# Spreading the preparation of an attention row over two bodies instead of one

## The chip, the cores and the metric

The kernel runs on one core of a Trainium2 chip. The metric is device time in microseconds (us) for one execution. Engines: PE (matrix products and transposes), DVE (vector engine), ACT (scalar engine), POOL (GpSimd) and SP, which issues DMAs. Every engine works through its own list of instructions in order; they meet only through semaphores.

## The reference, cut to what matters

A block of gated cross-attention (self-attention and attention over a context of 1601 rows, both with 8 groups of 2 heads of 128) is followed by a gated layer of experts. The change touches the attention alone:

```python
ln_out = _ln(hidden_states, ln_w, ln_b)
q = _fp8_linear_pertensor(ln_out, wq, wq_scale, q_in_scale).reshape(b, s, g, hpg, d)
q = _ln(q, qln_w, qln_b)
...
v = _fp8_linear_pertensor(ln_out, wv, wv_scale, v_in_scale).reshape(b, s, g, d)
core = _gqa(q, k, v).reshape(b, s, nh * d)
qx = _fp8_linear_pertensor(ln_out, wqx, wqx_scale, qx_in_scale).reshape(b, s, g, hpg, d)
...
kvx = jnp.einsum('bsi,oi->bso', cond, w_kv_x)
kx, vx = jnp.split(kvx, 2, axis=-1)
kx = _ln(kx.reshape(b, sc, g, d), kxln_w, kxln_b)
xout = _gqa(qx, kx, vx).reshape(b, s, nh * d)
cat = jnp.concatenate([core, xout], axis=-1)
catq = _div_clamp_fp8(cat, proj_smooth)
```

There are 8 batch entries `b` with 256 tokens each. One pair of entry and group, 64 in all, is called a row here.

## The kernel before

**Bodies and steps.** Attention runs as 64 bodies, one for each row (entry b, group g), and each has 15 steps k: two for the self-attention's key tiles and thirteen for the context's. In a step PE makes the scores of tile k + 2 (three products of 512 columns), does the jobs that a table gives to the step, and then adds tile k's values, `pv(k)` (twelve products). ACT takes two exponentials of each score tile (`p_f` in f32, `p_hi` in f16). The difference `p_lo` is DVE's for even tiles (`low`, L972) and POOL's for odd ones (L1112).

**Jobs.** Beside its own attention a body prepares the next row. The 25 jobs of this preparation and `OT` pass one after another through two PSUM slots of `work`: PE fills a slot, ACT and DVE empty it, and a job needs the slot of the job before the last. `SP0`, `SP1` project a tile of tokens to queries, key and value (16 products); `KV0` to `KV6` project two context tiles each to key and value (12 products; `KV6` one tile, 6 products); `ST` and `KT` turn normalised queries and keys by transposes; `MS` and `MX` make score products of which DVE takes only the maxima; `NS` and `NC` bring the negated maxima into the queries; `OT` turns the rounded output of the row before. Once an entry, `XA0`, `XA1` turn the quantised tokens and `PJ0`, `PJ1` make the output projection (32 products each). `STEP_JOBS` (L62) is the table.

**Normalisation.** DVE gathers statistics with bn_stats as projections come out (L867, L876). `norms` (L921) then makes mean and reciprocal deviation in a chain of 17 small operations (helper lines L152 to L174), each waiting for the last; it runs twice a row, first for the self part and context tiles 0 to 7, then for tiles 8 to 12. Inside the first chain `bend` (L947) makes eight products of 128 columns. ACT then scales the self part (L706, ten instructions, within job `KV6`), and POOL the keys (L1123), with `key_terms` (L1084 to L1090) before.

**Outputs.** `take_outputs` (L981 to L985) divides the sums in PSUM and writes `yo`, once for the self part (step 2) and once for the context part (at the end of a body). Its last instruction frees the PSUM sums (`o_free`): `pv(2)` waits for the first, and the next body's `pv(0)` for the second. `round_outputs` (L796 to L799) then prepares the rounding of `yo`, which POOL continues (L1065, L1069).

**Loops.** The program runs body 0 of an entry, body 1, a loop of two passes over bodies 2 to 5, then 6 and 7. Body 6 carries the work on the next entry's tokens and context, body 1 the normalisation of the tokens, body 0 the output projection.

Of the kernel before, what the change touches and what calls it, by code (L numbers as in the profile page):

```python
# [18 lines left out]
ALU = mybir.AluOpType  # L19
# [9 lines left out]
P = 128  # L29
# [32 lines left out]
STEP_JOBS = {0: ["SP0", "KV0"], 1: ["SP1", "KV1"], 2: ["KV2", "KV3"], 3: ["KV4", "KV5"], 4: ["KV6", "OT"], 5: ["ST0"],  # L62
             6: ["ST1", "KT0"], 7: ["MS0"], 8: ["MS1", "KT1"], 9: ["MX0", "MX1"], 10: ["NS", "MX2", "MX3"],
             11: ["MX4"], 12: ["MX5", "MX6"], 13: ["MX7"], 14: ["NC"]}
ROUND_JOBS = {12: ["XA0"], 13: ["XA1"]}
OUTPUT_JOBS = {5: ["PJ0"], 6: ["PJ1"]}
PREP_JOBS = 25
ROW_JOBS = G * (PREP_JOBS + 1) + 4
KV_TILES = [(2 * j, 2) for j in range(CT // 2)] + [(CT - 1, 1)]
# [9 lines left out]
def body_jobs(attend, prep, ot, phase_a, pj):  # L79

    steps = []
    for k in range(NT):
        names = [n for n in STEP_JOBS.get(k, []) if (ot if n == "OT" else prep)]
        if phase_a:
            names += ROUND_JOBS.get(k, [])
        if pj:
            names += OUTPUT_JOBS.get(k, [])
        steps.append(names)
    return steps
# [25 lines left out]
def plan(engine, fori):  # L115

    every = PREP_JOBS + 1
    engine.body(-1, G - 1, Jobs(0, 0), attend=False, phase_a=True, new_row=True, ot=False)
    at = PREP_JOBS + 2
    engine.body(0, 0, Jobs(0, at), ot=False)
    at += PREP_JOBS

    def rest(b, last):

        half = b * (ROW_JOBS // 2)  # L130
        engine.body(b, 1, Jobs(half, at))
        with fori(0, 2) as i:
            engine.body(b, i * 2 + 2, Jobs(half + i * every, at + every), parity=0, pair=i + 1)
            engine.body(b, i * 2 + 3, Jobs(half + i * every, at + 2 * every), parity=1, pair=i + 1)
        engine.body(b, 6, Jobs(half, at + 5 * every), phase_a=not last)
        engine.body(b, 7, Jobs(half, at + 6 * every + (0 if last else 2)), prep=not last, new_row=not last)
        return half, at + 7 * every + (0 if last else 2)

    with fori(0, B - 1) as b:
        half, n = rest(b, False)  # L140
        engine.body(b + 1, 0, Jobs(half, n), pj=True)
    half, n = rest(B - 1, True)
    engine.tail(B - 1, Jobs(half, n - PREP_JOBS))
# [34 lines left out]
def attention_block(nc, a, x1_dram, inv_smooth, slots, w_split):  # L178

    with ExitStack() as ctx:  # L180
# [203 lines left out]
        ctx_in = sb("ctx_in", [P, SC], F32)  # L384
# [97 lines left out]
        PIECE_HI_STEP, PIECE_LO_STEP = 11, 12  # L482
        CTX_HI_STEPS, CTX_LO_STEPS = (6, 10), (7, 11)
# [7 lines left out]
        def parity_of(g, parity):  # L491
            return g % 2 if parity is None else parity

        class Body:


            def index(self, b, g, parity, pair):
                self.b, self.g = b, g
                self.at = b * G + g if not isinstance(b, int) or b >= 0 else None
                self.pr = b * G + g + 1 if self.at is not None else 0  # L500
                self.ap = parity_of(g, parity)
                self.pp = 1 - self.ap
                self.pair = b * (G // 2) + (g // 2 if pair is None else pair)


        def order(steps, attend, phase_a):

            if attend or not phase_a:
                return steps
            return [sum(ROUND_JOBS.values(), [])] + [[n for n in names if n[:2] != "XA"] for names in steps]  # L510

        class PE(Body):
# [8 lines left out]
            def job(self, name, jobs):  # L521
# [10 lines left out]
                elif kind == "SP":  # L532
                    if j == 0 and self.new_row:
                        pe.wait_ge(*self.seen["XA1"])
                    for to, n, t, at in ((0, QW, 0, 0), (QW, D, 1, QW), (512, QW, 3, EW), (512 + QW, D, 2, EW + QW)):
                        for i in range(2 * CK):
                            src = (xq_hi, xq_lo)[i % 2]
                            last = nc.tensor.matmul(w[:, to:to + n], src[:, t, i // 2, j * P:(j + 1) * P],
                                                    w_self[:, i // 2, bass.ds(self.wg * (2 * EW) + at, n)],
                                                    start=(i == 0), stop=(i == 2 * CK - 1))  # L540
                elif kind == "KV":
                    pe.wait_ge(ctx_split, (self.row + 1) * CK)
                    t0, n = KV_TILES[j]
                    for t in range(t0, t0 + n):
                        r = rows_of(t)
                        o = w[0:r, (t - t0) * 2 * D:(t - t0 + 1) * 2 * D]
                        for i in range(3 * CK):
                            c, part = i // 3, i % 3
                            last = nc.tensor.matmul(o, (ctx_hi, ctx_hi, ctx_lo)[part][:, c, t * P:t * P + r],  # L549
                                                    (wkv_hi, wkv_lo, wkv_hi)[part][:, c, bass.ds(self.wg * 2 * D, 2 * D)],  # L550
# [12 lines left out]
                elif kind == "MX":  # L563
                    if j == 0:
                        pe.wait_ge(kxT_hi_done, self.pr * 2 + 2)
# [78 lines left out]
            def body(self, b, g, jobs, attend=True, prep=True, ot=True, phase_a=False, new_row=False, pj=False, parity=None, pair=None):  # L644
                self.index(b, g, parity, pair)
                self.row = b + 1 if new_row else b
                self.new_row = new_row
                self.wg = 0 if new_row else g + 1
                self.ot = self.at
                self.nc_job = jobs.back(1)  # L650
                steps = order(body_jobs(attend, prep, ot, phase_a, pj), attend, phase_a)
                for k, names in enumerate(steps):
                    if attend and k + LEAD < NT:
                        self.scores(k + LEAD)
                    if prep and k + LEAD >= NT and len(steps) == NT:
# [5 lines left out]
                if not attend:  # L661
                    for k in range(LEAD):
                        self.scores(k, 1)
# [7 lines left out]
        class ACTE(Body):  # L671
# [3 lines left out]
            def job(self, name, jobs):  # L675
                act, w, pp = self.act, work[:, jobs.slot(), :], self.pp
                j = int(name[2:]) if name[2:] else 0
                kind = name[:2]
                free = slot_free[jobs.slot()]
# [8 lines left out]
                elif kind == "SP":  # L688
                    nc.scalar.activation(raw_self[:, j, :].rearrange("p (s n) -> p s n", n=EW),
                                         w.rearrange("p (s n) -> p s n", n=512)[:, :, 0:EW], ACT.Copy)  # L690
                    nc.scalar.activation(v_hi[:, pp, j, 0:D], w[:, 512 + QW:512 + EW], ACT.Copy, scale=col("wv_s"))\
                        .then_inc(vself_hi_done, 1)
                elif kind == "KV":
# [4 lines left out]
                    nc.scalar.activation(v_hi[0:r, pp, ST + t0:ST + t0 + n, 0:D], o[:, :, D:2 * D], ACT.Copy).then_inc(kv_evac, 1)  # L698
                    if j == len(KV_TILES) - 1:

                        act.wait_ge(norm_bias_done, self.pr + 1)
                        for st in range(ST):
                            for i, s in enumerate(SLICES):
                                o = raw_self[:, st, s + 1:s + D]
                                src = bent[:, st, i, 1:D] if i < 4 else o
                                last = nc.scalar.activation(o, src, ACT.Identity, bias=norm_bias[:, st, i:i + 1],  # L706
                                                            scale=rstd[:, st * 5 + i:st * 5 + i + 1])
                            last.then_inc(self_norm[st], 1)
# [19 lines left out]
            def split_ctx(self, c):  # L728

                self.act.wait_ge(ctx_loaded, self.b * (16 * CK) + 16 * (CK + c + 1))  # L730
                nc.scalar.activation(ctx_hi[:, c, :], ctx_in[:], ACT.Copy).then_inc(ctx_hi_done, 1)
# [18 lines left out]
            def body(self, b, g, jobs, attend=True, prep=True, ot=True, phase_a=False, new_row=False, pj=False, parity=None, pair=None):  # L750
                self.index(b, g, parity, pair)
                self.cat_g = G - 1 if pj else g - 1
                steps = order(body_jobs(attend, prep, ot, phase_a, pj), attend, phase_a)
                if not attend:
                    for c in range(CK):
                        self.split_ctx(c)
                for k, names in enumerate(steps):
                    if attend and k + 1 < NT:
                        self.exp(k + 1)
                    if attend and prep and k + 1 == NT:  # L760
# [1125 lines left out]
```

## Time and profile before

| | |
|---|---|
| time, median of 3 runs | 3754.91 us (3748.84 to 3758.67) |
| the profiled execution | 3757.57 us |
| its span, first to last instruction | 3755.8 us |
| mean granted TensorE clock | 0.925 |
| busy share PE, DVE, ACT, POOL | 79%, 78%, 57%, 35% |

A matmul's busy time holds the latency of its end, so matmuls that follow each other overlap by about 0.16 us; work is best read from the distance between starts. Five of the eight bodies of an entry (2, 3, 4, 5 and 7) look the same in every slice of the trace and are called plain here. The first value product of the first body starts at 170.75 us after the first instruction, and the last one of the last body ends at 3487.39 us. What follows is the last output projection and the experts.

### The profile page before, as it was taken

What the parts mean: (1) busy time and instruction counts of PE and PEld (TensorE: products, weight loads), DVE (VectorE), ACT (ScalarE), POOL (GpSimd) and SP (SyncE); (2) the same over time, 40 slices, a digit from 0 to 9 for tenths busy, and PEclk for the clock granted to TensorE, in tenths of its full rate; (3) what the DMA queues carried; (4) which work ended last, traced back from release to release, by engine and by line L of the source; (5) the groups of instructions that cost most, each with busy time, mean ns of one, the idle gap of its engine ahead of it and who ended that gap; (6) DMA issues with size and microseconds to landing.
All of it is one profiled execution on the core that took longest, in us unless ns stands there. A gap on an engine that the chain in (4) does not pass through costs nothing. (4 is left out here: it accounts for less than half of the span.)

```text
span 3755.8 us, 83200 instructions
## 1 busy us (share of the span) xinstructions
PE 2982.4 (79%) x27075; PEld 2203.7 (59%) x27075; DVE 2933.3 (78%) x8509; ACT 2131.0 (57%) x4696; POOL 1314.2 (35%) x1445
## 2 busy tenths in 40 slices
PE   0578878788878878788878878787888878888677
PEld 0356656565656656565656656565656656666444
DVE  6688887888878887888878887888878887877523
ACT  0356655566656665566646655566656665666222
POOL 2133343334323343334423343334423343333222
PEclk9899989998999999998999999999989989998889
DMA  5000001000000001000000001000000000000512
GB/s 192 29 16 17 8 25 34 16 15 18 19 29 14 13 25 34 15 12 22 19 25 15 15 25 34 12 13 24 19 26 18 12 25 22 17 17 14 182 57 76
DMA packets 81320, 114.90 MB, mean 31 GB/s; under 512 B 7328, under 2 KB 67616, under 8 KB 80160
## 3 DMA queue, kind: packets, MB, share of 16 engines
q1 hardware_dynamic: 79392, 105.86, 8.9%
q8 instruction: 199, 3.26, 0.4%
q0 software_dynamic: 1536, 4.20, 0.3%
q14 instruction: 193, 1.58, 0.1%
HBM read 83.54 MB, written 26.49 MB: 29 GB/s over the span
## 5 line engine op out<-in xcount | busy, mean ns | idle before, releaser
L1112 POOL TENSOR_TENSOR p_lo<-p_f,p_hi 128x512 f16<-128x512 f32 x448 | 529.3, 1181 | 1619.0 <-ACT p_hi L748 1617.9
L639 PE MATMUL o_ps<-v_hi,p_hi 128*128 128x129 f16 (+1 forms) x3840 | 757.8, 231 | 4.9 <-DVE yo L985 3.7
L641 PE MATMUL o_ps<-v_hi,p_lo 128*128 128x129 f16 (+1 forms) x3840 | 756.0, 231 | 0.0
L640 PE MATMUL o_ps<-v_lo,p_hi 128*128 128x128 f16 (+1 forms) x3840 | 754.9, 230 | 0.0
L747 ACT ACTIVATE p_f<-score 128x512 f32<-128x512 f32 (+1 forms) x960 | 572.0, 596 | 201.0 <-PE score L620 184.7
L748 ACT ACTIVATE p_hi<-score 128x512 f16<-128x512 f32 (+1 forms) x960 | 577.0, 601 | 0.0
L903 DVE TENSOR_REDUCE mx<-work 128x1 f32<-128x802 f32 x512 | 488.8, 986 | 48.5 <-PE work L569 46.7
L549 PE MATMUL work<-wkv_hi,ctx_hi 128*128 128x256 f16 (+3 forms) x1664 | 458.2, 275 | 33.2 <-DVE v_lo L873 33.0
L549 PE MATMUL work<-wkv_lo,ctx_hi 128*128 128x256 f16 (+3 forms) x1664 | 456.1, 274 | 0.0
L549 PE MATMUL work<-wkv_hi,ctx_lo 128*128 128x256 f16 (+3 forms) x1664 | 455.7, 274 | 0.0
L639 PEld LDWEIGHTS o_ps<-v_hi,p_hi 128*128 128x128 f16 (+1 forms) x3840 | 398.7, 104 | 44.0 <-DVE yo L985 4.7
L640 PEld LDWEIGHTS o_ps<-v_lo,p_hi 128*128 128x128 f16 (+1 forms) x3840 | 397.9, 104 | 32.2 <-issue 2.3
L972 DVE TENSOR_TENSOR p_lo<-p_f,p_hi 128x512 f16<-128x512 f32 (+1 forms) x512 | 370.9, 724 | 51.5 <-ACT p_hi L748 43.5
L641 PEld LDWEIGHTS o_ps<-v_hi,p_lo 128*128 128x128 f16 (+1 forms) x3840 | 397.3, 103 | 0.0
L618 PE MATMUL score<-selfT_hi,kxT_hi 128*128 128x512 f16 (+1 forms) x832 | 337.6, 406 | 55.0 <-ACT p_hi L748 31.2
L697 ACT ACTIVATE raw_k<-work 128x256 f32<-128x256 f32 (+1 forms) x448 | 165.0, 368 | 312.7 <-PE work L549 312.7
L619 PE MATMUL score<-selfT_lo,kxT_hi 128*128 128x512 f16 (+1 forms) x832 | 334.5, 402 | 0.0
L620 PE MATMUL score<-selfT_hi,kxT_lo 128*128 128x512 f16 (+1 forms) x832 | 331.8, 399 | 0.0
L569 PE MATMUL work<-kxT_hi,selfT_hi 128*128 128x401 f16 x1024 | 247.0, 348 | 72.4 <-DVE mx L903 48.7
L706 ACT ACTIVATE raw_self<-bent,norm_bias,rstd 128x127 f32<-128x127 f32 x512 | 209.5, 480 | 140.3 <-DVE norm_bias L958 140.3
L1065 POOL TENSOR_TENSOR q_sum<-yo,q_mag 128x1024 f32<-128x1024 bf16 x64 | 160.0, 2501 | 313.4 <-DVE q_mag L799 313.4
L549 PEld LDWEIGHTS work<-wkv_hi,ctx_hi 128*128 128x128 f16 (+1 forms) x1664 | 165.3, 99 | 95.2 <-DVE v_lo L873 64.5
(256 smaller groups left out, 6669.3 us busy)
## 6 DMA issues: line engine op xcount, KB each, us to landing
smooth<-inv_smooth SPq DMA_DIRECT2D x64, 256.0 KB, 3.4
piece<-in_w_experts SPq DMA_DIRECT2D x64, 216.0 KB, 3.2
ctx_in<-in_ctxT SPq DMA_DIRECT2D x16, 800.5 KB, 4.8
w_split<-piece_hi SPq DMA_DIRECT2D x64, 108.0 KB, 2.6
w_split<-piece_lo SPq DMA_DIRECT2D x64, 108.0 KB, 3.0
w_stage<-in_w_self SPq DMA_DIRECT2D x8, 768.0 KB, 7.0
ew_hi<-w_split SPq DMA_DIRECT2D x1, 6048.0 KB, 26.4
ew_lo<-w_split SPq DMA_DIRECT2D x1, 6048.0 KB, 42.4
```

The costliest lines, as they stand in the source:

```text
L549: last = nc.tensor.matmul(o, (ctx_hi, ctx_hi, ctx_lo)[part][:, c, t * P:t * P + r], (wkv_hi, wkv_lo, wkv_hi)[part][:, c, bass.ds(self.wg * ...
L618: nc.tensor.matmul(o, k_hi, q_hi, start=True, stop=False)
L619: nc.tensor.matmul(o, k_hi, q_lo, start=False, stop=False)
L620: nc.tensor.matmul(o, k_lo, q_hi, start=False, stop=True).then_inc(scores_done, 1)
L639: nc.tensor.matmul(o, ph, v_hi[0:r, ap, k, :], start=first and j in (0, 3), stop=False, skip_group_check=True)
L640: nc.tensor.matmul(o[:, 0:D], ph, v_lo[0:r, ap, k, :], start=False, stop=False, skip_group_check=True)
L641: last = nc.tensor.matmul(o, pl, v_hi[0:r, ap, k, :], start=False, stop=final, skip_group_check=True)
L747: nc.scalar.activation(p_f[0:r, k % RING, :], s, ACT.Exp, scale=SCALE)
L748: nc.scalar.activation(p_hi[0:r, k % RING, :], s, ACT.Exp, scale=SCALE).then_inc(exp_done, 1)
L903: nc.vector.tensor_reduce(mx[:, j % 2, 4 + j // 2:5 + j // 2], spans, AX_XY, ALU.max).then_inc(free, 1)
L972: nc.vector.tensor_tensor(p_lo[0:r, k % RING, :], p_f[0:r, k % RING, :], p_hi[0:r, k % RING, :], ALU.subtract)\
L1112: nc.gpsimd.tensor_tensor(p_lo[0:r, m % RING, :], p_f[0:r, m % RING, :], p_hi[0:r, m % RING, :], ALU.subtract).then_inc(plo_pool, 1)
```

## The change

Each body now does two halves of preparation for two different rows. Its projections (`SP0`, `SP1`, `KV0` to `KV5`) are for the row after the next, and their values are written into the buffers of the row that is being attended, in tiles whose value products have been issued. The rest (`KV6`, turning, maxima) is for the next row. The table gives nearly every step one projection and one other job, and `MX` with an even number stands where only the first key tile is there:

```diff
-STEP_JOBS = {0: ["SP0", "KV0"], 1: ["SP1", "KV1"], 2: ["KV2", "KV3"], 3: ["KV4", "KV5"], 4: ["KV6", "OT"], 5: ["ST0"],
...
+STEP_JOBS = {0: ["KV6"], 1: ["ST0"], 2: ["ST1"], 3: ["KT0", "MS0"], 4: ["KT1", "KV0"], 5: ["SP0", "MX0"], 6: ["KV1", "MS1"],
+             7: ["SP1", "MX2"], 8: ["KV2", "MX4"], 9: ["NS", "OT", "MX6"], 10: ["KV3", "MX1"], 11: ["MX3", "MX5"],
+             12: ["KV4", "MX7"], 13: ["NC"], 14: ["KV5"]}
+PROJECT_JOBS = ("SP0", "SP1", "KV0", "KV1", "KV2", "KV3", "KV4", "KV5")
...
-OUTPUT_JOBS = {5: ["PJ0"], 6: ["PJ1"]}
+OUTPUT_JOBS = {11: ["PJ0"], 13: ["PJ1"]}
...
+            def kv_home(self, j):
+
+                return (self.pr, self.pp) if j == len(KV_TILES) - 1 else (self.pq, self.ap)
```

ACT's scaling of the self part leaves `KV6` and stands at the ends of steps 12 and 13, one token tile each, with a bias that DVE makes for each tile alone. The context is loaded and split in two parts by columns, in bodies 5 and 6, and the work on the next entry's tokens moves from body 6 to body 5:

```diff
+            def scale_self(self, st):
+
+                self.act.wait_ge(norm_bias_done, self.pq * ST + (st + 1))
...
-        CTX_HI_STEPS, CTX_LO_STEPS = (6, 10), (7, 11)
+        CTX_STEPS = {G - 3: (0, 9, 13), G - 2: (1, 4, 6)}
+        SCALE_STEPS = (12, 13)
...
+                    if proj and k in SCALE_STEPS:
+                        self.scale_self(SCALE_STEPS.index(k))
```

The two chains of statistics are cut differently. The first, over the self part alone, is spread over steps 7 to 11 with the bends; the second, over all 13 context tiles, runs as a whole in `KV6`, now in step 0. `round_outputs` goes ahead of the jobs of step 0. POOL scales both key tiles in step 2 and makes `key_terms` in step 12:

```diff
-        NORM_JOBS = (3, 4)
+        SELF_CHAIN = {8: 4, 9: 4, 10: 4, 11: 99}
...
-                lo, hi = ((0, 10 + KT_TILES[0][1]), (10 + KT_TILES[0][1], 10 + CT))[half]
+                lo, hi = ((0, 10), (10, 10 + CT))[half]
...
+                    if k == 0 and attend and ot:
+                        self.round_outputs(self.at - 1)
+                    if attend and k % 2 == 1:
+                        self.low(k + 1)
...
-        NORM_TILES = {4: KT_TILES[0], 6: KT_TILES[1]}
+        NORM_STEP, KEY_STEP = 2, 12
...
-                    if attend and ot and k == 2:
+                    if attend and ot and k == 4:
                         self.round_difference(ro[:], self.at - 1, ro_sum, ro_done)
```

The program starts with a body of projections alone and one with all of the preparation, both without attention; the last body but one projects nothing and the last prepares nothing. The inner loop over bodies 2 to 5 is written out.

On DVE, at the start of a body, before: from `low(2)` over `SP1` and `KV1` to the first `take_outputs` (`o_ps` are the sums of the value products, `v_lo` the low half of a value tile).

```order
L971 ISA
L972 TENSOR_TENSOR p_lo<-p_f,p_hi 128x512
L863 REGISTER_ALU
L864 SCALAR_TENSOR_TENSOR v_lo<-work,cols,v_hi 128x128
L867 BN_STATS stats<-raw_self 128x6 x5
L871 REGISTER_ALU
L873 TENSOR_TENSOR v_lo<-work,v_hi 128x256
L876 BN_STATS stats<-raw_k 128x6 x2
L981 RECIPROCAL o_rinv<-o_ps 128x3
L982 RECIPROCAL o_rinv<-o_ps 128x1
L983 ISA
L985 SCALAR_TENSOR_TENSOR yo<-o_ps,o_rinv,smooth 128x128 x4
```

There is no chain ahead of these outputs; it comes after them. On DVE now, in step 0: the rounding of `yo`, job `KV6`, and the first operation of the chain of context statistics (`st_a`).

```order
L803 TENSOR_SCALAR yo<-yo 128x1024
L804 TENSOR_SCALAR q_mag<-yo 128x1024
L806 TENSOR_SCALAR q_mag<-q_mag 128x1024
L882 REGISTER_ALU
L884 TENSOR_TENSOR v_lo<-work,v_hi 65x128
L887 BN_STATS stats<-raw_k 65x6
L936 REGISTER_ALU
L177 TENSOR_TENSOR st_a<-stats 128x13
```

The rest of the chain follows without another job between. On DVE now, the end of that chain, then `low(2)`, `ST0` (`selfT_lo`) and the first outputs.

```order
L164 SCALAR_TENSOR_TENSOR st_c<-st_c,st_d 128x13
L936 REGISTER_ALU
L165 SCALAR_TENSOR_TENSOR rstd<-st_c,rstd 128x13
L936 REGISTER_ALU
L978 REGISTER_ALU
L979 TENSOR_TENSOR p_lo<-p_f,p_hi 128x512
L894 TENSOR_TENSOR selfT_lo<-work,selfT_hi 128x128
L896 SCALAR_TENSOR_TENSOR selfT_lo<-work,shift,selfT_hi 128x2x128 x2
L988 RECIPROCAL o_rinv<-o_ps 128x3
L989 RECIPROCAL o_rinv<-o_ps 128x1
L992 SCALAR_TENSOR_TENSOR yo<-o_ps,o_rinv,smooth 128x128 x4
L894 TENSOR_TENSOR selfT_lo<-work,selfT_hi 128x128
```

The whole chain moved ahead of the first outputs. On ACT before, at the end of a body: exponentials of the last tile (65 rows) and of the next row's first tiles, and `NC`'s copy (`selfT_lo`).

```order
L747 ACTIVATE p_f<-score 65x512
L748 ACTIVATE p_hi<-score 65x512
L744 ISA
L747 ACTIVATE p_f<-score 128x512
L748 ACTIVATE p_hi<-score 128x512
L681 REGISTER_ALU
L722 ACTIVATE selfT_lo<-work 1x512
```

On ACT now, the same place: `KV4`'s copies, the scaling of one token tile (L729), the last tile's exponentials, `NC`'s copy, the second scaling, and the next row's first exponential.

```order
L702 ACTIVATE raw_k<-work 128x256
L703 ACTIVATE v_hi<-work 128x2x128
L725 ISA
L729 ACTIVATE raw_self<-bent,norm_bias,rstd 128x127 x4
L729 ACTIVATE raw_self<-raw_self,norm_bias,rstd 128x127
L751 REGISTER_ALU
L754 ACTIVATE p_f<-score 65x512
L755 ACTIVATE p_hi<-score 65x512
L686 REGISTER_ALU
L717 ACTIVATE selfT_lo<-work 1x512
L725 REGISTER_ALU
L729 ACTIVATE raw_self<-bent,norm_bias,rstd 128x127 x4
```

The two scalings and `KV4` moved in among the last exponentials; the next row's first exponential and `KV5` follow them.

## Rows read from the trace of the kernel before

**Rows 1.** Windows: length, busy of PE, PEld, DVE, ACT, POOL; clock, DMA share, GB/s

```profile
747.77:795.42 47.65, 41.08 (x397) 30.83 (x395) 39.55 (x120) 31.54 (x70) 17.78 (x20) 0.96 0.05 17
...
581.31:641.22 59.91, 49.02 (x460) 37.72 (x458) 40.72 (x123) 31.64 (x70) 17.78 (x20) 0.94 0.16 51
641.22:700.19 58.97, 43.45 (x397) 31.45 (x394) 54.30 (x167) 31.40 (x70) 18.61 (x20) 0.94 0.01 2
...
890.57:956.98 66.41, 50.25 (x413) 35.98 (x411) 56.37 (x137) 36.96 (x80) 29.91 (x24) 0.82 0.08 24
```

**Rows 2.** Waits of PE in the plain body at 747.77: total, times, longest

```profile
PE work L586 <- DVE v_lo L873: 3.0, 1, 3.0
```

**Rows 3.** Timeline of PE, same body: start, duration, line, tiles

```profile
748.45 0.38 PE L618 MATMUL score<-selfT_hi,kxT_hi 128*128 128x512 f16 x1
...
749.10 0.27 PE L538 MATMUL work<-w_self,xq_hi 128*128 x1
...
750.43 0.27 PE L549 MATMUL work<-wkv_hi,ctx_hi 128*128 x1
...
751.74 0.22 PE L639 MATMUL o_ps<-v_hi,p_hi 128*128 128x129 f16 x1
...
752.42 0.38 PE L618 MATMUL score<-selfT_hi,kxT_hi 128*128 128x512 f16 x1
...
771.67 0.71 PE L556 MATMUL work<-ident,raw_self 128*128 128x128 f32 x5
```

**Rows 4.** Timeline of DVE, same body

```profile
749.72 0.41 DVE L796 TENSOR_SCALAR yo<-yo 128x1024 bf16<-128x1024 bf16 x1
...
750.98 0.68 DVE L972 TENSOR_TENSOR p_lo<-p_f,p_hi 128x512 f16<-128x512 f32 x1
...
761.86 0.88 DVE L156 SCALAR_TENSOR_TENSOR rstd<-st_c,rstd 128x18 f32<-128x18 f32 x1
...
765.75 0.27 DVE L873 TENSOR_TENSOR v_lo<-work,v_hi 65x128 f16<-65x128 f32 x1
...
766.25 1.74 DVE L168 TENSOR_TENSOR st_a<-stats 128x5 f32<-128x5 f32 x1
767.91 0.15 DVE L169 TENSOR_TENSOR st_b<-stats 128x5 f32<-128x5 f32 x1
...
770.80 0.17 DVE L156 SCALAR_TENSOR_TENSOR rstd<-st_c,rstd 128x5 f32<-128x5 f32 x1 [0.20 <-DVE st_c L155]
771.09 0.69 DVE L972 TENSOR_TENSOR p_lo<-p_f,p_hi 128x512 f16<-128x512 f32 x1
...
772.08 0.87 DVE L890 SCALAR_TENSOR_TENSOR selfT_lo<-work,shift,selfT_hi 128x256 f16<-128x256 f32 x2
...
792.10 0.18 DVE L981 RECIPROCAL o_rinv<-o_ps 128x3 f32<-128x3 f32 x1 [0.73 <-PE o_ps L641]
...
792.38 1.12 DVE L985 SCALAR_TENSOR_TENSOR yo<-o_ps,o_rinv,smooth 128x128 bf16<-128x128 f32 x4
```

**Rows 5.** Timeline of POOL, same body

```profile
751.14 2.51 POOL L1065 TENSOR_TENSOR q_sum<-yo,q_mag 128x1024 f32<-128x1024 bf16 x1 [4.63 <-DVE q_mag L799]
...
761.55 1.15 POOL L1112 TENSOR_TENSOR p_lo<-p_f,p_hi 128x512 f16<-128x512 f32 x1 [4.66 <-ACT p_hi L748]
...
766.08 1.88 POOL L1123 TENSOR_TENSOR raw_k<-raw_k,rstd 128x1016 f32<-128x1016 f32 x1
```

**Rows 6.** Timeline of ACT, same body

```profile
758.53 0.38 ACT L697 ACTIVATE raw_k<-work 128x256 f32<-128x256 f32 x1 [1.00 <-PE work L549]
...
765.14 1.65 ACT L706 ACTIVATE raw_self<-bent,norm_bias,rstd 128x127 f32<-128x127 f32 x4 [2.21 <-DVE norm_bias L958]
...
775.13 0.59 ACT L747 ACTIVATE p_f<-score 128x512 f32<-128x512 f32 x1
775.61 0.60 ACT L748 ACTIVATE p_hi<-score 128x512 f16<-128x512 f32 x1
...
791.31 0.59 ACT L722 ACTIVATE selfT_lo<-work 1x512 f16<-1x512 f32 x1 [1.60 <-PE work L580]
```

More of the change, by code:

```diff
@@ L88, in body_jobs @@
         steps.append(names)
+    if phase_a and not attend:
+        steps[0] = sum(ROUND_JOBS.values(), []) + steps[0]
     return steps
@@ L130, in rest @@
         half = b * (ROW_JOBS // 2)
[L131 to L137, printed above, removed]
+        n = at
+        for g in range(1, G):
+            proj, prep, phase_a = not (last and g >= G - 2), not (last and g == G - 1), not last and g == G - 3
+            engine.body(b, g, Jobs(half, n), prep=prep, proj=proj, phase_a=phase_a)
+            n += len(sum(body_jobs(True, prep, proj, True, phase_a, False), []))
+        return half, n
     with fori(0, B - 1) as b:
@@ L142, in plan @@
     half, n = rest(B - 1, True)
[L143 removed]
+    engine.tail(B - 1, Jobs(half, n))
 NEWTON = 3
@@ L697, in job @@
                     nc.scalar.activation(raw_k[0:r, t0:t0 + n, :], o[:, :, 0:D], ACT.Copy)
[L698 to L708, printed above, removed]
+                    nc.scalar.activation(v_hi[0:r, vp, ST + t0:ST + t0 + n, 0:D], o[:, :, D:2 * D], ACT.Copy).then_inc(kv_evac, 1)
                 elif kind == "ST":
@@ L748, in exp, with body @@
                 nc.scalar.activation(p_hi[0:r, k % RING, :], s, ACT.Exp, scale=SCALE).then_inc(exp_done, 1)
[L750 to L751 removed]
+            def body(self, b, g, jobs, attend=True, prep=True, proj=True, ot=True, phase_a=False, pj=False):
+                self.index(b, g)
                 self.cat_g = G - 1 if pj else g - 1
[L753 to L756, printed above, removed]
+                steps = body_jobs(attend, prep, proj, ot, phase_a, pj)
+                if phase_a and not attend:
+                    for part in range(len(CTX_PARTS)):
+                        self.split_ctx(part)
                 for k, names in enumerate(steps):
@@ L877, in job @@
                     if j == len(KV_TILES) - 1:
-                        for _ in self.norms(last, 1):
+                        for _ in self.norms(last, row, 1):
                             pass
-                    if t0 + n == KT_TILES[0][1]:
-                        self.chain = self.norm_self(last)
-                    if j in NORM_JOBS:
-                        for _ in range(8):
-                            next(self.chain, None)
                 elif kind == "ST":
```

253 lines of the change are left out of this document (133 added, 120 removed).

## The prediction

> **What bounds the kernel now.** I read the windows first, one for each body of an entry [rows 1]. A plain body, of which an entry has five, takes 47.65 us; PE is busy for 41.08 of it and DVE for 39.55. Neither fills it, so a body is set by how the two wait for each other, and 6.57 us of PE's time are idle. The list of waits says where: 3.0 us in one piece ahead of `OT` [rows 2], while DVE is in the first chain of statistics and the value job behind it; the other six waits of that list are 0.4 to 0.7 each. The granted clock of 0.96 means that PE also spends a piece of each body at the lower of its two levels; that piece follows the long wait and costs about 1.8 us, inside the 41.08. The special bodies are longer: 59.91 with the output projection, 58.97 with the normalisation of tokens, 66.41 with tokens and context of the next entry.
>
> The timelines then give the durations. PE issues scores in 0.65 us (748.45 to 749.10), `SP` in 1.33, a two-tile `KV` in 1.31 (750.43 to 751.74), a tile's value products in 0.68 (751.74 to 752.42); `ST` is 0.71 less the 0.16 that overlaps the next, 0.55 [rows 3].
>
> **The change, part by part.** PE's work in a plain body is the same jobs and products, so I carry its 41.1 us over, the piece at the lower clock with it (it may grow: the body of 66.41, with more idle, shows 0.82 [rows 1]), and ask where PE is idle now. DVE gains two small bias operations, 0.2 us.
>
> *The head of a body.* The clock starts where DVE ends the second outputs and so frees `pv(0)`. From there to the first outputs, which free `pv(2)`, DVE now has, in this order [rows 4]: the rounding, 1.26 us (749.72 to 750.98); `KV6`, 0.50 (765.75 to 766.25); the chain, 3.06 from its second operation (767.91) to its end (770.97); `low(2)` and `ST0`, 1.86 (771.09 to 772.95); the outputs, 1.40 (792.10 to 793.50). That is 8.1 us. PE has to fill it with two tiles of values (1.36), two of scores (1.30) and `ST0`, `ST1` (1.10): 3.8 us. Before, it had `SP0`, `SP1` and three `KV` jobs as well. So at least 4.3 us of PE are idle.
>
> To this come stalls of DVE that the trace shows. A small chain operation that meets a POOL operation in flight lasts until that one ends: L168 took 1.74 us where its neighbour took 0.15, ending with POOL's scaling of keys; L156 took 0.88 instead of 0.17, ending with a `p_lo` of POOL [rows 4, 5]. In the new order POOL starts `q_sum`, 2.51 us [rows 5], when the rounding ends at 1.3 us and runs to 3.8; the chain is ready at 1.8 and waits 2.0. The next `p_lo` of POOL (tile 3) becomes ready at some 4.2 us, two exponential pairs (1.08 each [rows 6]) and `ST0`'s copy after `pv(0)`, and so falls inside the chain: between 0 and 1.16, and I take the 0.7 of the L156 row. The head is then 10.8 us against 3.8 of work: 7.0 idle. Its bounds are 4.3 (no stall) and 9.4 (the whole `p_lo`, and `low(2)` losing the race against POOL's scaling of keys, 1.88, that starts on the same signal).
>
> *The middle, steps 3 to 12.* One projection and one reduction or turn per step suit two slots well: while ACT and DVE empty a projection, PE has a reduction, values and scores to issue. But `KT1` waits for `KT0`'s slot, and `MS1`, `MX4`, `MX5` and `KV4` for a maximum that DVE takes after `bn_stats` or bends. Walked through with the same durations these are 0.3 to 0.6 us each, 2.0 in all. Bounds: 0, and the 6.57 that a body waits in all today.
>
> *The tail, steps 12 to 14.* From the end of `KV4`'s products ACT now has in one line [rows 6]: two copies, 0.7; scaling, 2.0 (1.65 for four, and a fifth); the last tile's exponentials, 1.08; `NC`'s copy, 0.5; the second scaling, 2.0; the next row's exponentials, 1.08; `KV5`'s copies, 0.7. That is 8.1, or 7.6 where their ends overlap. Then DVE takes `KV5` (0.7) and the outputs (1.4) before `pv(0)` may run: 9.7 us. PE's work there is `MX7` (0.3), three tiles of values (2.0) and of scores (2.0), `NC` (0.2), `KV5` (1.3), `KV6` (0.65): 6.5. Idle: 3.2, of which 3.0 beyond the overlap of ends. Bounds: 0 (ACT runs ahead) to 4.5 (the bias comes 1.3 late from step 11).
>
> *Plain body:* 41.1 + 7.0 + 2.0 + 3.0 = 53.1 us, 5.45 more than now. What leaves is the 6.57 of waits; the late one in their place is the head.
>
> *Special bodies.* They cost 12.3, 11.3 and 18.8 us above a plain one [rows 1]. A body with more idle takes more in. The output products are 3.5 us each (32 at `KV`'s pace); the first, in step 11, delays `KV4` and the scalings behind it in full, the second lies half in ACT's tail: 5.3 instead of 12.3. Tokens bring DVE 14.75 us (54.30 less 39.55) into steps 5 to 14, where some 8 of its new idle (53.1 less 39.8) lie: 6.5 instead of 11.3. The next entry's work (DVE 16.8, POOL 12.1) is spread over two bodies: about 11 instead of 18.8. Together 20 less an entry, 7 times: 140. Each of the three could lie anywhere from 0 to its present cost.
>
> *Ends.* One more body of preparation at the start, eight projections of about 2 us: 15 later. The last body but one has no projections: 4 saved.
>
> *Sum.* 62 bodies x 5.45 = 338; less 140; plus 11: 209 us. On the profiled execution's 3757.6 this is 3967; the median of the runs is 2.7 below it, so **3964**.
>
> **A rule against this change.** On the two rows above the trace alone says that DVE waits. The Trainium skill, page "SBUF — State Buffer", section "Who interferes with whom", says that a DVE instruction with two SBUF inputs contends with a GpSimd instruction that reads SBUF, and that whoever issues first holds the port for the whole instruction. The 1.74 us and 0.88 us rows agree with it. By the rule every such meeting costs, the bends' and the race of `low(2)` too; what that gives is the third rival below.
>
> **Rivals.**
> - *PE is kept fed.* With maxima no longer bunched in steps 9 to 13 the middle and tail have no idle, and POOL's operations slip past the chain: 41.1 + 4.3 = 45.4, 2.25 less than now; 62 x 2.25 + 140 - 11 = 269 less: 3486. It decides for faster as soon as a plain body has under 8.6 us idle (62 x 2.08 = 129). For it: DVE's load without the two stalls is 37.5 us (39.55 less 2.3, plus the new 0.2) and evenly spread, and today's 3.0 us wait disappears. Against: 4.3 at the head are certain from rows, and ACT's line in the tail has no slack.
> - *Slower by little.* No stall by POOL at the head (4.3 idle), the rest as forecast: 50.4, 62 x 2.75 - 129 = 41 more, 3796.
> - *Every meeting with POOL costs.* The whole `p_lo` at the head (0.5 more), `low(2)` behind the scaling of keys (1.9), two `p_lo` of POOL on the bends in steps 9 to 11 (0.9 each): 4.2 more, 57.3; 62 x 9.65 - 129 = 469 more, 4224. For it: L168 and L156. Against: DVE and POOL get the same signal ahead of `low(2)`, and no row shows POOL going first.
>
> **How the numbers follow.** Forecast (3860 to 4100): 0.46. Slower by little (3770 to 3860): 0.23. Every meeting costs (above 4100): 0.12. PE kept fed (below 3744): 0.14. Idle near 8.6, no difference: 0.05. A measurement tells 0.3%, 11 us, from no change. So slower 0.81, same 0.05, faster 0.14. The range 3750 to 4140 leaves out the faster cases and about half of the third rival, some 2 in 10; the forecast's own is 3860 to 4100.
>
> **What would show it.** In a plain body after: an idle stretch of PE of 5 to 8 us ahead of `pv(2)`, released by the first outputs' `yo`; `st_a` of the long chain lasting about 2 us, ending with `q_sum`; ACT without a gap from `KV4` to `KV5`, with PE waiting for the second outputs; a plain body of 50 us or more; special bodies that exceed a plain one by less than now. I am wrong if `pv(2)` follows `ST1` within 3 us, or if a plain body is under 49.7.

## The result and the profile after

The changed kernel takes 4337.6 us (median of 4 runs, 4334.6 to 4338.2) against 3754.1: 1.155 of the time before, interval 1.154 to 1.157. The forecast was 3964. The direction was right, the size was not: 583 us more instead of 209, and outside the range.

The windows of the changed kernel, as in [rows 1]: a plain body first, then the bodies with the output projection, with the tokens, and the two that share the next entry's work. The columns are the stretch, its length, each engine's busy time with its count of instructions, the granted clock, DMA.

```profile
866.22:924.44 58.22, 42.22 (x394) 30.87 (x395) 43.18 (x123) 31.01 (x71) 17.92 (x20) 0.91 0.05 13
668.98:739.96 70.98, 51.56 (x458) 38.29 (x459) 45.31 (x127) 29.97 (x67) 17.15 (x20) 0.90 0.13 42
739.96:808.08 68.12, 47.50 (x395) 33.63 (x394) 53.34 (x166) 32.45 (x74) 19.84 (x21) 0.88 0.01 3
982.65:1052.23 69.58, 45.61 (x410) 32.73 (x411) 54.92 (x138) 35.37 (x80) 26.50 (x24) 0.86 0.06 16
1052.23:1110.14 57.91, 44.03 (x394) 32.06 (x395) 44.77 (x124) 32.38 (x71) 17.93 (x20) 0.90 0.07 22
```

A plain body grew from 47.65 to 58.22 us, with PE 1.1 us busier and 16.0 us idle instead of 6.6. The special bodies stand above it by 12.8, 9.9, 11.4 and nothing; before it was 12.3, 11.3 and 18.8.

Where PE's 16.0 idle us are, the list of its waits in the plain body says (engine and line that waited, what released it, us in total, times, the longest), in answer to [rows 2]. The first row's second wait, of 1.35 us, is the one ahead of `pv(0)`.

```profile
PE o_ps L649 <- DVE yo L992: 9.7, 2, 8.4
PE work L559 <- DVE mx L909: 1.9, 1, 1.9
PE work L579 <- DVE mx L909: 1.4, 2, 0.8
PE work L590 <- DVE mx_neg L974: 1.3, 1, 1.3
PE work L572 <- DVE kxT_lo L904: 0.7, 1, 0.7
PE work L584 <- DVE mx L909: 0.4, 1, 0.4
PE work L579 <- DVE v_lo L884: 0.3, 1, 0.3
PE score L628 <- ACT p_hi L755: 0.2, 1, 0.2
```

The 3.0 us ahead of `OT` are gone, as forecast. In their place stands one wait of 8.4 us ahead of `pv(2)`, and in the middle of the body 4.8 us, of which `KV4` (L559) alone has 1.9. DVE's timeline shows the 8.4 us, from the end of the rounding to the first outputs (start, duration, engine, line, operation, output and inputs; in brackets the idle time ahead):

```profile
867.04 0.43 DVE L806 TENSOR_SCALAR q_mag<-q_mag 128x1024 bf16<-128x1024 bf16 x1
...
867.90 1.82 DVE L177 TENSOR_TENSOR st_a<-stats 128x13 f32<-128x13 f32 x1
869.64 0.17 DVE L178 TENSOR_TENSOR st_b<-stats 128x13 f32<-128x13 f32 x1
...
870.43 1.12 DVE L183 TENSOR_TENSOR st_d<-st_d,eps_w 128x13 f32<-128x13 f32 x1
...
873.44 0.17 DVE L165 SCALAR_TENSOR_TENSOR rstd<-st_c,rstd 128x13 f32<-128x13 f32 x1
873.73 2.39 DVE L979 TENSOR_TENSOR p_lo<-p_f,p_hi 128x512 f16<-128x512 f32 x1
...
877.28 1.12 DVE L992 SCALAR_TENSOR_TENSOR yo<-o_ps,o_rinv,smooth 128x128 bf16<-128x128 f32 x4
...
884.09 1.23 DVE L904 TENSOR_TENSOR kxT_lo<-work,kxT_hi 128x1024 f16<-128x1024 f32 x1 [4.11 <-ACT kxT_hi L714]
```

and POOL's, in the same stretch:

```profile
867.55 2.13 POOL L1077 TENSOR_TENSOR q_sum<-yo,q_mag 128x1024 f32<-128x1024 bf16 x1 [1.49 <-DVE q_mag L806]
870.37 1.15 POOL L1124 TENSOR_TENSOR p_lo<-p_f,p_hi 128x512 f16<-128x512 f32 x1 [0.69 <-ACT p_hi L755]
873.69 1.89 POOL L1130 TENSOR_TENSOR raw_k<-raw_k,rstd 128x1016 f32<-128x1016 f32 x1 [2.17 <-DVE rstd L165]
```

Three instructions of DVE are long, and each ends within 0.55 us of the POOL instruction beside it: L177 at 869.72 with `q_sum` at 869.68, L183 at 871.55 with `p_lo` at 871.52, `low(2)` at 876.12 where the scaling of keys ended at 875.58. No semaphore stands between these pairs, so DVE and POOL meet here without one. The last is 2.39 us where the same operation takes 0.69 [rows 4]: DVE started 0.04 us after POOL.

The trace also has the other outcome of this race. In the first body of the run and in six bodies of the last entry DVE comes first, and POOL's scaling is the long one (2.39 instead of 1.89); the rows are of one of the six:

```profile
3789.35 0.69 DVE L979 TENSOR_TENSOR p_lo<-p_f,p_hi 128x512 f16<-128x512 f32 x1
```

```profile
3789.39 2.39 POOL L1130 TENSOR_TENSOR raw_k<-raw_k,rstd 128x1016 f32<-128x1016 f32 x1 [2.18 <-DVE rstd L165]
```

The five of the six that do all of a plain body's work take 55.3 to 56.1 us, with `pv(2)` at 10.5 us of the body instead of 12.3. In the other 56 bodies that prepare a row DVE loses. The seven stand outside the program's loop over the entries; whether that decides it is not shown.

What PE does behind the 8.4 us, in its timeline:

```profile
878.53 0.29 PE L649 MATMUL o_ps<-v_hi,p_hi 128*128 128x129 f16 x1 [8.39 <-DVE yo L992]
...
879.80 0.63 PE L628 MATMUL score<-selfT_hi,kxT_hi 128*128 128x512 f16 x1
...
881.08 1.91 PE L572 MATMUL work<-ident,raw_k 128*128 128x128 f32 x8
...
883.81 0.38 PE L628 MATMUL score<-selfT_hi,kxT_hi 128*128 128x512 f16 x1
```

A score product lasts 0.63 us at 879.8 and 0.38 at 883.8. The windows of the wait, of the work behind it and of what follows say why (columns as above):

```profile
872.85:878.50 5.65, 0.00 (x0) 0.00 (x0) 5.39 (x15) 0.00 (x0) 3.58 (x4) 0.50 0.00 0
878.53:883.00 4.47, 4.47 (x24) 3.58 (x25) 1.45 (x4) 0.00 (x0) 0.00 (x0) 0.50 0.02 4
883.10:893.00 9.90, 9.16 (x94) 6.99 (x92) 5.83 (x14) 6.73 (x13) 3.52 (x3) 1.00 0.00 2
```

The granted clock falls to its lower level, 1.2 GHz, while PE waits, and stays there for 4.5 us of work. `KT0` stands in this piece, ACT's copy behind `KT0`, and DVE waits 4.11 us for that copy.

The middle and tail: DVE in steps 9 to 11, and ACT from `KV4`'s copies on, which answer to [rows 4, 6].

```profile
905.28 1.12 DVE L950 SCALAR_TENSOR_TENSOR bent<-raw_self,mean,gain 128x128 f32<-128x128 f32 x1
...
909.34 0.93 DVE L163 TENSOR_TENSOR st_c<-rstd 128x10 f32<-128x10 f32 x1
...
911.53 0.69 DVE L979 TENSOR_TENSOR p_lo<-p_f,p_hi 128x512 f16<-128x512 f32 x1
912.14 1.88 DVE L909 TENSOR_REDUCE mx<-work 128x1 f32<-128x802 f32 x2
```

```profile
914.99 0.38 ACT L703 ACTIVATE v_hi<-work 128x256 f16<-128x256 f32 x1
915.25 1.63 ACT L729 ACTIVATE raw_self<-bent,norm_bias,rstd 128x127 f32<-128x127 f32 x4
...
918.12 0.57 ACT L717 ACTIVATE selfT_lo<-work 1x512 f16<-1x512 f32 x1
918.60 1.63 ACT L729 ACTIVATE raw_self<-bent,norm_bias,rstd 128x127 f32<-128x127 f32 x4
...
921.74 0.36 ACT L703 ACTIVATE v_hi<-work 128x256 f16<-128x256 f32 x1
```

ACT's line in the tail is as forecast, with no gap. DVE meets two more `p_lo` of POOL in the middle (0.35 becomes 1.12, 0.17 becomes 0.93):

```profile
905.06 1.19 POOL L1124 TENSOR_TENSOR p_lo<-p_f,p_hi 128x512 f16<-128x512 f32 x1 [5.15 <-ACT p_hi L755]
909.10 1.16 POOL L1124 TENSOR_TENSOR p_lo<-p_f,p_hi 128x512 f16<-128x512 f32 x1 [2.84 <-ACT p_hi L755]
```

The maxima of `MX3` and `MX5` stand behind them from 912.14; `KV4` waits for the first.

### The profile page after: what moved, and what is told of

The parts are those of the page before. It is cut to its first block and busy times, and to the rows that moved or that the text cites. A ratio compares the mean times of both kernels' runs of the same rounds, so it can differ in the third digit from the quotient of the medians.

```text
span 4335.5 us, 81872 instructions
## 1 busy us (share of the span) xinstructions
PE 3042.2 (70%) x27075; PEld 2196.9 (51%) x27075; DVE 3102.5 (72%) x8637; ACT 2107.4 (49%) x4696; POOL 1301.4 (30%) x1445
## 5 line engine op out<-in xcount | busy, mean ns | idle before, releaser
L979 DVE TENSOR_TENSOR p_lo<-p_f,p_hi 128x512 f16<-128x512 f32 (+1 forms) x512 | 450.2, 879 | 218.5 <-ACT p_hi L755 202.2
L754 ACT ACTIVATE p_f<-score 128x512 f32<-128x512 f32 (+1 forms) x960 | 571.3, 595 | 64.5 <-PE score L630 41.1
L559 PE MATMUL work<-wkv_hi,ctx_hi 128*128 128x256 f16 (+1 forms) x1664 | 468.7, 282 | 141.6 <-DVE mx L909 130.6
L559 PE MATMUL work<-wkv_hi,ctx_lo 128*128 128x256 f16 (+1 forms) x1664 | 467.2, 281 | 0.0
L559 PE MATMUL work<-wkv_lo,ctx_hi 128*128 128x256 f16 (+1 forms) x1664 | 466.9, 281 | 0.0
L714 ACT ACTIVATE kxT_hi<-work 128x1024 f16<-128x1024 f32 (+1 forms) x128 | 107.6, 840 | 694.7 <-PE work L572 694.7
L579 PE MATMUL work<-kxT_hi,selfT_hi 128*128 128x401 f16 x1024 | 268.6, 345 | 143.2 <-DVE mx L909 104.0
L904 DVE TENSOR_TENSOR kxT_lo<-work,kxT_hi 128x1024 f16<-128x1024 f32 (+1 forms) x128 | 127.2, 994 | 304.8 <-ACT kxT_hi L714 304.8
L559 PEld LDWEIGHTS work<-wkv_hi,ctx_hi 128*128 128x128 f16 (+1 forms) x1664 | 168.3, 101 | 264.3 <-DVE mx L909 157.3
```

Of the source, the lines that this page charges most:

```text
L754: nc.scalar.activation(p_f[0:r, k % RING, :], s, ACT.Exp, scale=SCALE)
L979: nc.vector.tensor_tensor(p_lo[0:r, k % RING, :], p_f[0:r, k % RING, :], p_hi[0:r, k % RING, :], ALU.subtract)\
```

## Experiments

Each run is of the changed kernel with one edit, unless it says otherwise. Times of before in the same runs were 3750.8 to 3755.4.

**The race of `low(2)`.** POOL's scaling of keys also waits until DVE's second `p_lo` of the body is done.

```diff
                         pool.wait_ge(stat_step, self.pr * STAT_STEPS + STAT_STEPS)
+                        if attend:
+                            pool.wait_ge(plo_dve, self.at * DVE_LO + 2)
```

> The kernel after, with one wait more: POOL's scaling of keys waits until DVE's low(2) is done, so that low(2) no longer waits for POOL (2.39 us there, 0.69 alone). Theory A (the head sets the body: DVE's line from the second outputs to the first, which free pv(2)): low(2) 1.7 us shorter, pv(2) 1.7 earlier, plain body 58.2 -> 56.5, time 4337 - 62 x 1.7 = about 4232. Rival B (what counts at the head is the line of the keys: chain, POOL's scaling, KT0's turn): the scaling starts 0.7 later, so no gain or up to 0.7 more a body, 4337 to 4380.

Measured: 4240.6 us, 1.129 of before (1.128 to 1.131). DVE's row in a plain body is now

```profile
854.61 0.69 DVE L979 TENSOR_TENSOR p_lo<-p_f,p_hi 128x512 f16<-128x512 f32 x1
```

and POOL's scaling starts at 855.38, 0.9 behind the chain's end, without harm. So 97 us hung on one lost race: 1.7 us for each of the 56 bodies that had lost it (97 / 56). The five bodies of the last entry that had won it stay where they were, at 55.5 to 56.2 us. The 97 us include what a shorter piece at 1.2 GHz gives: the body's clock is 0.94, not 0.91.

**The outputs ahead of the keys' chain.** The chain behind `KV6` is begun there and run to its end only after `take_outputs(0)`.

```diff
-                        for _ in self.norms(last, row, 1):
-                            pass
+                        self.late = self.norms(last, row, 1)
+                        next(self.late)
...
                         self.take_outputs(0, g)
+                    if prep and k == ST:
+                        for _ in self.late:
+                            pass
```

> The kernel after, with the chain of context statistics behind the first outputs instead of ahead of low(2). Theory A (outputs free pv(2), that alone sets the head): KV6 ends at 1.65 us, low(2) meets q_sum and ends at 4.1 to 5.9, ST0 and outputs 2.4: pv(2) at 6.5 to 8.3 instead of 12.3, plain body 4.0 to 5.7 shorter, 3980 to 4090. Rival B (the line of the keys sets it too): chain from 6.5 to 9.6, scaling to 11.6, KT0 at 11.7 instead of 14.9, so about 3 us a body at most, part of it by the clock: 4150 to 4200, and PE now idle ahead of KT0 instead of ahead of pv(2).

Measured: 4159.2 us, 1.108 (1.106 to 1.110). PE's timeline of a plain body (54.5 us) has

```profile
842.54 0.28 PE L649 MATMUL o_ps<-v_hi,p_hi 128*128 128x129 f16 x1 [2.51 <-DVE yo L992]
...
847.51 1.09 PE L572 MATMUL work<-ident,raw_k 128*128 128x128 f32 x8 [2.22 <-POOL raw_k L1135]
```

`pv(2)` comes 5.9 us earlier, but the keys' chain and scaling now end last: `KT0` waits for them. The idle time up to `KT0` falls from 8.4 to 4.7 us, and the line to the keys now sets the head. `low(2)`, which stands ahead of the chain here, still takes 2.23 us, beside `q_sum`.

**PE kept busy in the head.** `ST1`'s five transposes are issued twelve times over (the same result), some 6 us of work in the 8.4 us wait.

```diff
-                    for i, s in enumerate(TURNED):
+                    for i, s in list(enumerate(TURNED)) * (12 if j == 1 else 1):
```

> The kernel after, with ST1's five transposes done twelve times over: 6.0 us of PE work more in each body, all of it in the idle stretch ahead of pv(2). Theory A with the clock (pv(2), scores, KT0 and MS0 run at the lower level from 12.3 to 16.8 because PE stood idle before): the lower stretch goes, 2.2 us a body: plain 56.0, time about 4200, with more work done. Rival C (the lower level costs nothing since others wait anyway, or transposes do not keep the clock up): 4337. If the filled stretch were not idle time: 6 us a body more, 4700.

Measured: 4266.8 us, 1.136 (1.134 to 1.139): 71 us less with more work. The window of a plain body:

```profile
850.37:908.14 57.77, 47.67 (x449) 36.43 (x450) 43.24 (x123) 31.10 (x71) 17.92 (x20) 0.97 0.04 13
```

The piece at the lower level shrinks (0.97 instead of 0.91). The gain is about half of what the theory gave: 0.5 us in this body, up to 2.1 in other plain ones and 1.2 to 4.3 in those with the tokens. PE still waits 2.4 us ahead of `pv(2)`, and behind this shorter wait the clock is at 1.2 GHz again (0.50 from 864 to 866 us).

**The scalings one step later.**

```diff
-        SCALE_STEPS = (12, 13)
+        SCALE_STEPS = (13, 14)
```

> The kernel after, with ACT's two scalings of the self part one step later, at the ends of steps 13 and 14: the last tile's exponentials come ahead of the first, the next row's and KV5's copies ahead of the second. Theory D (ACT's line in the tail sets the second outputs): from KV4's end to pv(0) 1.5 to 2.0 us less, plain body 56.2 to 56.7, about 4215 to 4245. Rival E (DVE's maxima and NC set the tail, ACT's line just ends with them): under 0.5 a body, 4305 to 4340.

Measured: 4370.2 us, 1.164 (1.162 to 1.166), 33 slower: all theories failed here. ACT's line only moves: the second scaling now delays the next row's second exponentials, POOL's first `p_lo` with them, and that meets the rounding at the start of the body (0.43 before):

```profile
873.01 1.27 DVE L806 TENSOR_SCALAR q_mag<-q_mag 128x1024 bf16<-128x1024 bf16 x1
```

so the head becomes 0.9 us longer. ACT's place in the tail is not free to choose.

**The self chain's pieces earlier.**

```diff
-        SELF_CHAIN = {8: 4, 9: 4, 10: 4, 11: 99}
+        SELF_CHAIN = {8: 6, 9: 6, 11: 99}
```

> The changed kernel with the pieces of the projected row's chain issued at steps 8 and 9 (six each) and the rest at 11, none at 10. In the changed kernel VectorE has no idle time from 31.5 to 48.4 us of a plain body, and TensorE waits 1.86 us ahead of KV4 for a maximum that stands behind the pieces of step 10. Theory P (the place of the pieces costs): MX3's maximum comes about 1.2 us earlier, KV4 too, and nothing takes it back: 62 x 1.0 = 60 less, about 4275. Rival L (VectorE's whole line from step 7 to step 12 is the bound, wherever its pieces stand): the waits move to MX6, MX1 and MX3, and the time stays within 20 of 4337.

Measured: 4246.8 us, 1.131 (1.129 to 1.133): 91 less, more than theory P gave. In PE's waits of a plain body the row of `KV4` is gone:

```profile
PE o_ps L649 <- DVE yo L992: 9.7, 2, 8.4
PE work L579 <- DVE mx L909: 1.4, 2, 0.8
PE work L590 <- DVE mx_neg L974: 1.3, 1, 1.3
PE work L579 <- DVE v_lo L884: 0.9, 1, 0.9
PE work L572 <- DVE kxT_lo L904: 0.5, 1, 0.5
...
```

0.6 of the 1.9 us come back at `MX3` (L579 behind `KV3`'s `v_lo`), the rest stays won. The gain is not that of a shorter list: DVE has the same operations ahead of `MX3`'s maximum as without the edit, twelve pieces of the chain among them. It comes to that maximum 1.3 us earlier (at 44.6 us of the body instead of 45.9), is 1.3 us less busy, and the body is 1.3 us shorter, because the bends and the chain no longer meet POOL's `p_lo` (at most 0.35 and 0.22 us each). So rival L had the bound right, DVE's line up to `MX3`'s maximum; it had left out what POOL adds to that line.

**One Newton step less in the self chain.** The first of a row's two chains has two steps instead of three, counted so that all waits keep their values.

```diff
-    for _ in range(NEWTON):
+    for _ in range(newton):
```

> The changed kernel with two Newton steps instead of three in the root of the projected row's self statistics: three operations of VectorE, 0.6 us with their waits, leave steps 8 to 11 (the value is less exact for it). Rival L (VectorE's line is the bound of the middle): the 0.6 us come off a body, 62 x 0.6 = 37 less, about 4300. Theory P (only what stands ahead of MX3 counts): one of the three ops at most stands there; about 0.2 us a body, 4325. If the middle is not set by VectorE at all: 4337 within 10.

Measured: 4338.1 us, 1.155 (1.153 to 1.157): no change. One of the three operations leaves the pieces of step 10, but the four that make the bias take its place ahead of `MX3`'s maximum, which comes at 45.9 us of the body as before. The other two leave the place behind `MX5`'s maximum, where nothing waits. So DVE's work behind `MX5`'s maximum does not count here; what a shorter line ahead of `MX3`'s maximum gives, this run does not test.

**Two output buffers**, on top of the outputs ahead of the chain: the first outputs no longer wait for `q_sum`, which moves behind the scaling of keys.

```diff
-        yo = sb("yo", [P, 1024], BF16)
+        yo = sb("yo", [P, 2, 1024], BF16)
...
-                        if ot:
-                            self.dve.wait_ge(ro_sum, self.at)
                         self.take_outputs(0, g)
...
-                    if attend and ot and k == 1:
+                    if attend and ot and k == 3:
...
-                    if attend and ot and k == 4:
+                    if attend and ot and k == 6:
```

> The kernel that takes the first outputs ahead of the keys' chain (4159 us), with two output buffers in turn, so that the first outputs no longer wait for POOL's q_sum, and with q_sum moved from step 1 to step 3 and the difference from 4 to 6. Theory (POOL's q_sum is still in the head's line: low(2) lasts 2.23 us there instead of 0.69): outputs and chain come 1.5 us earlier, pv(2) starts at about 4.9 us of the body instead of 6.43, KT0 at 9.9 instead of 11.4, the plain body falls from 54.5 to about 53: 62 x 1.5 = 93 less, 4066. Rival (KT0 is set by the keys' scaling and copies, and q_sum, now behind the scaling, holds POOL's p_lo(5) or VectorE elsewhere): pv(2) comes early but the body loses it again at pv(5) or at KT1: 4130 to 4160.

Measured: 4192.3 us, 1.117 (1.115 to 1.119): 33 slower than without the buffers. `pv(2)` does come at 5.63 us of the body instead of 6.43, but `KT0` then waits 3.5 us instead of 2.2 for the scaling, and only 0.5 of a plain body are won. The bodies with tokens and with the next entry's work mostly lose 1 to 3 us each; which meeting in them costs this was not followed up. The four runs lie between 4178.7 and 4197.8.

**Filling the wait of the kernel before.** In the kernel before, `KV6`'s six products are issued four times over (the same result).

```diff
-                        for i in range(3 * CK):
+                        for i in list(range(3 * CK)) * (4 if j == len(KV_TILES) - 1 else 1):
```

> The kernel before, with KV6's six products issued four times over (the result is the same, since each group starts anew). That puts some 2.5 us of products into TensorE's wait of 3.0 us ahead of OT. Theory (the lower clock follows the wait): the stretch of 3.4 us at 1.2 GHz behind the wait goes, a plain body falls from 47.6 to about 46, and the time by 62 x 1.6 = 100 us, to about 3655. Rival (the wait ends when VectorE is through, and what stands behind it is set by VectorE too): no change within 0.3%, or up to 0.3 us a body slower because KV6 is copied later: 3754 to 3772.

Measured: 3814.7 us, 1.015 (1.014 to 1.017), slower, which neither expected. The wait ahead of `OT` shrinks to 1.1 us, but PE then waits 2.3 us for exponentials, and the other plain bodies stay at 47.6 to 48.5 us. The fourth body of an entry, 47.6 us before, has 53.5 on the mean of seven entries, which makes some 46 of the 59 us over the run; its list of waits begins

```profile
PE score L618 <- issue: 3.3, 1, 3.3
PE score L618 <- ACT p_hi L748: 2.3, 1, 2.3
PE work L586 <- DVE v_lo L873: 1.1, 1, 1.1
```

Over the run the waits of that kind are 43.9 us in 14 pieces, against 18.1 in 6 before; behind eleven of the 14 the score products last 0.63 us, as at 1.2 GHz. They stand at the first score products behind the fourth and the first body of an entry, where the program's loops go back to their start. What the issue waited for the trace does not say; the edit adds 18 products a body.

**The tokens two steps earlier.**

```diff
-                    if attend and k >= 5:
+                    if attend and k >= 3:
                         next(tokens, None)
```

> The changed kernel with the ten pieces of the tokens' normalisation (body g=1) issued from step 3 on instead of from step 5. Theory I (a special body takes no idle time in because its extra work stands where VectorE has none: in the changed kernel VectorE's idle time lies in steps 2 to 5, the tokens start behind it): two pieces, 3.0 us, go into some 3 us of idle time in steps 3 to 5, the body of 68.1 falls to about 65.5, and the time by 7 x 2.6 = 18, to about 4320. Rival E (the tokens cost their 10 us wherever they stand, since they also delay KT0's low half and the maxima): the body stays at 68.1 within 0.5, the time at 4337 within 5.

Measured: 4314.1 us, 1.150 (1.148 to 1.152), 23 less. The token body:

```profile
737.72:803.45 65.73, 45.58 (x396) 32.34 (x394) 55.17 (x167) 32.45 (x74) 19.31 (x21) 0.90 0.01 2
```

65.73 instead of 68.12, as theory I had it: here idle time took work in at the steps where it lies.

**Head and middle together**: outputs ahead of the keys' chain, and the self chain earlier.

> The changed kernel with two edits measured apart: the first outputs taken ahead of the keys' chain (4159, 178 less than the changed kernel) and the self chain's pieces at steps 8, 9 and 11 (4247, 91 less). If head and middle are separate terms of a body's sum they add: 4337 - 178 - 91 = 4068, a plain body of about 53. If one line through the body set both (what is won at KV4 is lost at the tail or the head): 4130 to 4160.

Measured: 4069.4 us, 1.086 (1.084 to 1.089). The sum of the two effects was 4068: head and middle are separate terms.

**The same with the tokens earlier and two Newton steps in every root.**

> The same with tokens from step 3 on, and with two Newton steps instead of three in every root (less exact values). The keys' chain then is 0.6 us shorter where TensorE waits 2.2 us for the keys' scaling ahead of KT0: 62 x 0.6 = 37 less than the kernel with the two edits, and the tokens 18 less: about 4013 if the terms add. A plain body of 52.4 is still 4.8 above the kernel before. If the shorter chain is not in the line: about 4050.

Measured: 3996.6 us, 1.066 (1.064 to 1.067). 73 more are gone. It is the best version of the changed order here, and still slower than before.

**Two Newton steps in the kernel before.**

```diff
-NEWTON = 3
+NEWTON = 2
```

> The kernel before with two Newton steps instead of three in every reciprocal root (the values are less exact for it). In a plain body of before VectorE has no idle time from 9.2 to 23.3 us, and TensorE waits 3.0 us in that stretch for it; 3 operations leave each of the two chains, 0.6 us each with their waits. Theory C (both chains are in the line that the body waits for): 62 x 1.2 = 75 less, about 3680. Rival S (only the chain ahead of the self scaling counts, the keys' chain lies beside ScalarE's scaling of 3.95 us): 62 x 0.6 = 37 less, about 3717. Rival 0: VectorE's chain is covered, 3754 within 11.

Measured: 3703.5 us, 0.987 (0.985 to 0.989): faster than both kernels, with less exact roots. A plain body:

```profile
734.06:781.06 47.00, 41.07 (x396) 30.86 (x394) 38.29 (x114) 31.51 (x70) 17.81 (x20) 0.96 0.06 16
```

0.65 us less, which fits rival S, by which three of the six operations count, and the wait ahead of `OT` falls from 3.0 to 2.2. The bodies with the tokens' work add the rest.

## Why the prediction was wrong

The steady entry answers best: its eight bodies were forecast 23.6 us longer (8 x 5.45 - 20) and are 75.5 longer (498.7 instead of 423.2). Of the 51.9 missing, 8 x 5.1 = 41 are the plain body and 11 the special ones.

| term of a plain body | forecast | measured |
|---|---|---|
| PE busy | 41.1 | 42.2 |
| head idle | 7.0 | 8.4 |
| middle idle | 2.0 | 4.8 |
| tail idle | 3.0 | 2.8 |
| sum | 53.1 | 58.2 |

**PE busy: carried over, too small by 1.1.** The text named that the piece at the lower clock may grow and gave it no price. In the plain body shown 4.5 us of work stand at the lower level, 3.4 before; at half speed that is some 0.5 of the 1.1, and the rest I can't place. The busy-head run gives the cost a size in the whole: 71 us come back when the wait is filled.

**Head: mechanism right, size 1.4 too small.** The order on DVE, the hold by `q_sum` (1.65 us over the usual 0.17; forecast 2.0, from a `q_sum` of 2.51 us that took 2.13) and the one by `p_lo` (0.95; taken as 0.7) came as written, and the head lies inside its bounds of 4.3 to 9.4. What failed is the judgement that `low(2)` would not lose the race, for which the text had the price (1.88) but no row with the outcome; it lost it in 56 of 63 bodies, 2.39 us instead of 0.69. The first run shows what that was worth: 97 us. The third rival, "Every meeting with POOL costs" (4224, with a chance of 0.12), was nearer than the forecast, and not by luck: of the 4.2 us that it added to a plain body, 3.5 are found in the trace (0.25 more from `p_lo` at the head, 1.7 from the race, 1.5 from two `p_lo` in the middle). The Trainium skill, page "SBUF — State Buffer", section "Who interferes with whom", says that a DVE instruction with two SBUF inputs contends with a GpSimd instruction that reads SBUF, that the port pair they share is an exclusive lock, and that the order of issue decides who blocks. The trace agrees, in all five places shown: 1.82, 1.12 and 2.39 us at the head, 1.12 and 0.93 in the middle.

**Middle: the step that failed most, by 2.8.** Five waits were forecast at 0.3 to 0.6, 2.0 in all; they are 0.74 (`KT1`), 0.38 (`MS1`), 0.60 (`MX4`), 0.77 (`MX5`) and, at `KV4`, 1.86. Two that were not named add 0.13 (`MX6`) and 0.30 (`MX3`). I had walked through the slots one job at a time and not DVE's queue across steps 8 to 11, where the chain's pieces, the bends and the maxima stand in one line, and I had put the meetings of this line with POOL at nothing: a bend and a chain operation are held there, by 0.77 and 0.76 us. The early-chain run keeps the operations ahead of `MX3`'s maximum and loses the two holds, and with them the wait at `KV4` and 91 us.

**Tail: right**, 2.8 against 3.0, and ACT's line has no gap, as forecast.

**Special bodies: the argument failed for two of three.** "A body with more idle takes more in" did not hold for the output projection (12.8 above a plain body, 5.3 forecast) and for the tokens (9.9; 6.5). More than half of PE's idle time lies ahead of step 3, and about half of DVE's ahead of the first piece of the tokens, while this work stood in steps 11 and 13 and from 5 on. The token run bears this out: moved to where DVE is idle, 2.4 us went in. But DVE's idle time in the later steps took nothing in either (14.8 us idle in the body with tokens, 15.0 in a plain one), and why is not shown. For the projection no move was tried; PE is 9.3 us busier in that body and 3.4 us longer idle; it holds a wait of 3.5 us for the issue of the next body's first scores, for which the forecast had no term. The next entry's two bodies cost 11.1 as forecast (11). Together 9 saved an entry, not 20: 7 x 11 = 77 us.

**Ends.** The fill grew from 170.8 to 188.2 us at the first `pv`, 17.4 (forecast 15).

Of the tests named, `st_a` ended with `q_sum`, `pv(2)` waited for the first outputs, ACT had no gap, and a plain body took more than 50 us. The wait of 8.4 us lies just outside the 5 to 8 that were named, and the body with the output projection exceeds a plain one by more than before (12.8, not 12.3). So the direction came from the mechanism that was forecast, the head; the size was missed at the race, at DVE's line in the middle and at the special bodies.

## What to carry to other kernels

Spreading work evenly over steps does not feed an engine when the longest serial line of a body, here statistics, scaling and outputs on DVE, sits at a place where PE has little else to do: before pricing such a change, write down for that place what PE can still issue. Walk each queue across several steps, not each job across its slots, and price a race that two engines enter on one signal as lost, or settle it by one more wait, which cost nothing here. Extra work in a body can go into idle time only if it is issued at the steps that have it.

## What the runs showed of the hardware

- Not only DVE's operations on two SBUF tensors are held by POOL: the rounding's L806, with one, took 1.27 us instead of 0.43 in the run with the later scalings, where a `p_lo` of POOL was in flight.
- When DVE and POOL were released by the same chain, POOL started at 873.69 and DVE at 873.73, and those 0.04 us decided over 1.7 us. With DVE 0.04 us ahead (3789.35 and 3789.39), POOL's scaling took 2.39 us instead of 1.89.
- More PE work made the changed kernel faster, by 71 us, where it filled a long wait (granted clock of the body 0.97 instead of 0.91). In the kernel before, the same idea put 18 instructions into a shorter wait and cost 59 us, with "issue" waits of some 3 us in a body that had none before in seven of eight entries.
